# The last tile's second interaction layer in two halves of 64 samples

### Which function is being tuned?

```python
# e: (1024, 39, 16), one row of each table per sample
h = e
for W in (W0, W1):                       # 128 x (39 * 39), then 128 x (39 * 128)
    h = einsum('bfd,bqd,hfq->bhd', e, h, W.reshape(128, 39, -1))
    outs.append(h)
z = sum(concatenate(outs, axis=1), axis=2)          # (1024, 256)
h = relu(concatenate([z, dense_ctx]) @ W_top1 + b_top1)   # 272 -> 512
h = relu(h @ W_top2 + b_top2)                       # 512 -> 256
y = h @ W_top3                                      # 256 -> 1
```

### Which lines change?

For the last tile alone, `layer2` is replaced by `last_layer2`, which does one half of the samples (64 columns) for a range of fields. The first half needs the first two chunks of the tile in `gram`, the second half all four. The first eight fields of the first half stand ahead of the last `sum_d`; the other 31, and then all 39 of the second half, behind it. Every field's weights are used once for each half.

```diff
--- before.py
+++ after.py
@@ -727,6 +727,18 @@
                     last = pe.matmul(top_ps[:, 0:BT], w1_sb[:, f, :], gram[:, f, :], start=(f == 0),
                                      stop=(f == F - 1))
                 last.then_inc(z2_ready, 1)
+
+            def last_layer2(half, fields):
+
+                t = TILES - 1
+                samples = slice(BT // 2 * half, BT // 2 * (half + 1))
+                pe.wait_ge(gram_copied, CHUNKS * t + CHUNKS // 2 * (half + 1))
+                pe.wait_ge(y_copied, t)
+                for f in fields:
+                    last = pe.matmul(top_ps[:, samples], w1_sb[:, f, :], gram[:, f, samples], start=(f == 0),
+                                     stop=(f == F - 1))
+                if half == 1:
+                    last.then_inc(z2_ready, 1)
 
             def top1(t):
                 pe.wait_ge(z1_copied, t + 1)
@@ -916,8 +928,10 @@
                         pe.wait_ge(w1_loaded, 16)
                         pe.wait_ge(top_loaded, 16 * 4)
                     layer2(t - 1)
+            last_layer2(0, range(8))
             sum_d(CHUNKS * TILES - 1)
-            layer2(TILES - 1)
+            last_layer2(0, range(8, F))
+            last_layer2(1, range(F))
             last_top(TILES - 1)
```

### What does the profiler show before the change?

One profiled execution on the slowest core, in us unless ns is written; L12 is line 12 of the kernel. 1 busy time (PEld: TensorE's weight loads), 2 busy tenths in 40 slices (PEclk: granted clock), 3 DMA queues, 4 the chain that ended last, 5 costly groups with the idle time before them and its releaser, 6 DMA issues.

```text
span 436.0 us, 9558 instructions
## 1 busy us (share of the span) xinstructions
PE 417.6 (96%) x4184; PEld 392.0 (90%) x4184; DVE 193.1 (44%) x264; ACT 142.8 (33%) x191; POOL 243.3 (56%) x232
## 2 busy tenths in 40 slices
PE   0999899998999999999999999999999999999987
PEld 0765899698999999999999999999999999999977
DVE  1738663581356514680447324760468135533100
ACT  3464035314331333341332343232334232203211
POOL 5777787787777777787777777777700000000000
PEclk9957889999999999999999999999999999999999
DMA  7952530361163205620373116520460016200000
GB/s 242 383 181 56 164 92 8 99 194 20 40 191 113 56 8 150 185 57 8 80 193 96 33 16 184 146 54 8 126 186 21 2 51 198 80 2 2 2 0 2
DMA packets 20992, 40.62 MB, mean 93 GB/s; under 512 B 8062, under 2 KB 11877, under 8 KB 20822
## 3 DMA queue, kind: packets, MB, share of 16 engines
q1 hardware_dynamic: 13014, 36.71, 27.5%
q0 software_dynamic: 7296, 1.88, 4.5%
q10 hardware_dynamic: 640, 1.42, 0.9%
HBM read 13.62 MB, written 0.00 MB: 31 GB/s over the span
## 4 chain that ended last, share of the span: by engine, by line
PE 74%; POOL 18%; issue 5%; DMA 1%; ACT 1%; DVE 0%; POOLq 0%
PE h1t_ps L685 40%; POOL rows_sb L321 18%; PE top_ps L727 14%; PE gram_ps L717 7%; PE top_ps L744 3%; PE work_ps L781 3%; PE work_ps L800 2%; PE work_ps L792 2%; PE top_ps L737 1%; PE top_ps L736 1%; PE top_ps L751 1%; DMA rows_sb<-tbl,ids_sb 1%; DMA ids_sb<-ids 0%; PE h1t_ps L767 0%; ACT gram L354 0%
## 5 line engine op out<-in xcount | busy, mean ns | idle before, releaser
L321 POOL DMA_INDIRECT rows_sb<-tbl,ids_sb x228 | 243.1, 1066 | 71.8 <-issue 69.2
L685 PE MATMUL h1t_ps<-w_sb,prods 117*128 117x128 f32 x1736 | 214.3, 279 | 1.4 <-DVE prods L553 1.2
L685 PEld LDWEIGHTS h1t_ps<-w_sb,prods 117*128 117x128 f32 x1736 | 202.7, 193 | 6.7 <-issue 3.1
L553 DVE TENSOR_TENSOR prods<-source_sb,x_sb 117x512 f32<-117x512 f32 x64 | 59.1, 957 | 54.5 <-PE h1t_ps L685 42.8
L727 PE MATMUL top_ps<-gram,w_sb 128*128 128x128 f32 x624 | 71.1, 276 | 1.4 <-ACT gram L354 1.4
L727 PEld LDWEIGHTS top_ps<-gram,w_sb 128*128 128x128 f32 x624 | 70.3, 192 | 1.5 <-ACT gram L354 1.5
L553 DVE TENSOR_TENSOR prods<-source_sb 117x1024 f32<-117x1024 f32 x64 | 58.2, 951 | 0.0
L354 ACT ACTIVATE gram<-gram_ps 128x1280 f32<-128x1280 f32 x32 | 39.6, 1236 | 55.2 <-PE gram_ps L717 55.2
L343 ACT ACTIVATE h1t_sb<-h1t_ps 128x512 f32<-128x512 f32 x31 | 18.5, 597 | 97.3 <-PE h1t_ps L685 97.3
L576 DVE TENSOR_TENSOR m_sb<-top_ps,given_m 128x512 f32<-128x512 f32 x7 | 4.8, 692 | 78.1 <-PE top_ps L737 78.1
L717 PE MATMUL gram_ps<-spread,h1t_sb 32*128 32x80 f32 x1024 | 36.3, 278 | 0.7 <-ACT h1t_sb L343 0.7
(11 more groups left out here) (73 smaller groups left out, 268.1 us busy)
## 6 DMA issues: line engine op xcount, KB each, us to landing
source_sb<-x_sb SPq DMA_DIRECT2D x154, 156.0 KB
rows_sb<-tbl,ids_sb POOLq DMA_INDIRECT x228
hot_near<-hot_ids SPq DMA_DIRECT2D x6, 512.0 KB, 3.8
w_sb<-w SPq DMA_DIRECT2D x1, 2496.0 KB, 18.4
source_sb<-x_sb SPq DMA_DIRECT2D x22, 78.0 KB
prods<-hot_ids SPq DMA_DIRECT2D x2, 640.0 KB, 7.8
prods<-hot_ids SPq DMA_DIRECT2D x2, 512.0 KB, 9.2
hot_tab_sb<-hot_tab ACTq DMA_DIRECT2D x1, 644.0 KB, 10.7
```

Source lines behind the costliest of these rows:

```text
L321: pool.indirect_dma_start(rows_sb[t % 2][:, f, :], None, tables[f], bass.IndirectOffsetOnAxis(ap=ids_sb[:, t, f:f + 1], axis=0))\
L553: dve.tensor_tensor(to[0:ROWS, k:k + many, :], part[0:ROWS, low:low + many, :], one.to_broadcast([ROWS, many, CHUNK]), ALU.mult).then_inc( ...
L685: last = pe.matmul(h1t_ps[n % 2][:, g, :], at, w0_sb[0:rows_of(k), k, :], start=(k == 0), stop=(k == NP - 1))
```

### How fast was the old version?

| | before |
|---|---|
| median of 3 runs | 437.9 us |
| the profiled execution's own time | 437.83 us |
| its span in the profile | 436.0 us |
| PE busy | 417.6 us (96%) |
| PE weight loads busy | 392.0 us (90%) |
| DVE / ACT / POOL busy | 193.1 / 142.8 / 243.3 us |
| mean granted TensorE clock | 0.977 of full speed |
| chain that ended last, share on PE | 74% |

### What was predicted before the run?

PE, busy 96% of the span, bounds the kernel: 16 instructions end at 417.9 us, sums over d take 1.07, the other 140 take 8.7, the top starts at 427.65 instead of 429.12, giving 436.4 us, range 435.4 to 437.7.

### Faster or slower?

The edit cost 1.3% of the run time.

| | before | after |
|---|---|---|
| median | 438.24 us (436.78 to 440.77, 4 runs) | 444.44 us (442.35 to 445.11, 4 runs) |
| ratio, 95% interval | | 1.0128 [1.009, 1.0166] |
| the profiled execution's own time | 437.83 us | 444.02 us |
| its span | 436.0 us | 442.2 us |
| PE busy | 417.6 us, 4184 instructions | 424.6 us, 4262 instructions |

A forecast was written before the change was run, and what follows sets the result against it.

The forecast's parts named there:

- PE's two openings: PE's waits for the copies of h1 and of the sums over d, about 0.9 and 1.4 us, 2.3 in all.
- the price of an instruction with 64 moving columns: Last tile's layer 2, 156 instructions: 62 ns each instead of 113, from starts of eight 39-column transposes 61 ns apart.
- 71 ns as a bound: Transposes' 0.57 us of loads without subtracting one load's length; at 71 ns per layer 2 instruction the change gains nothing.
- The prediction's rival: Layer 2 loads hide less behind 64 columns: 85 ns each, layer 13.3 us, kernel about 440.0 us; slower by over 0.5%: 0.06.
- The 16 instructions put ahead of the last sums over d: In the opening behind h1's copy: run from 416.9 to 417.9 us, about when the sums over d started before.
- The second half's wait for the last copy: In layer 2: ends near 420.4 us, long before PE gets there at about 422.8.
- 1.45 were forecast: Tail up to the top layers: they start at 427.65 us instead of 429.12, a gain of 1.45 us, 0.3%.

### Why was the prediction wrong?

**The main cause.** The change makes every weight load of the last tile's second layer twice, and the load, not the number of moving columns, sets what an instruction costs. With 128 x 128 weights an instruction costs 113 ns with 128 moving columns, 112 with 64 and 112 with 32; with 64 weight columns and 64 moving columns it costs 59 ns. So the layer went from 78 x 113 ns = 8.8 us to 156 x 112 ns = 17.5 us, 8.7 us more. PE's two openings, behind the copy of h1 and behind the copy of the sums, gave back 2.3 us. The rest is 6.4 us in the traces and 1.0128 [1.009, 1.0166] in the times, 438.24 to 444.44 us.

**The step that failed.** The term of the sum that was mis-sized is the price of an instruction with 64 moving columns: the prediction took 62 ns, with 71 ns as a bound, and 112 ns were measured. The 62 ns came from transposes elsewhere in the kernel, with 39 rows, 128 weight columns and 39 moving columns, whose loads start 61 ns apart. That was taken as the price of loading 128 weight columns in any instruction. It is not: f32 matmuls of the layer cut to 39 rows still cost 120 ns, cut to 64 rows 121 ns, and with 32 moving columns 112 ns. Why these transposes are cheap stays open. Neither size explains it alone, and that they are transposes does not either: the kernel's other f32 transposes, with 117 weight and 128 moving columns, cost 109 ns each and have loads of 181 ns. A sign was in the trace of the kernel before: the loads of the cheap transposes took 139 ns and those of the layer 192 ns, 53 ns more. The term was too small by 50 ns, times 156 that is 7.8 us, which is nearly all of the distance from the forecast 436.4 us to 444.44.

**The range.** It ended at 437.7 us because 71 ns, at which the change gains nothing, was held for an upper bound. It was not one even for the transposes. The layer's 113 ns were counted from its first start to the start of what follows; counted so, the eight transposes take (402.16 - 401.54) / 8 = 78 ns each:

```profile
401.54 0.69 PE L792 MATMUL work_ps<-ident_sb,x_sb 39*128 39x39 f32 x8
402.16 1.83 PE L685 MATMUL h1t_ps<-w_sb,prods 117*128 117x128 f32 x14
```

The prediction's rival named the right mechanism, loads that are not hidden behind 64 columns, but priced it at 85 ns and 440.0 us, and only 0.06 was given to slower. PE's loads were busy for 90% of the span before the change, a sign that the load might already be as long as the matmul, so that halving the columns would gain nothing.

**The price of a load.** With 128 weight columns the matmuls of these runs cost 112 ns from start to start, with 64 weight columns 59 ns, and with 39 rows in place of 128 they cost 120 ns. On the page "TensorE: Matmul & The Clock Gate" of the Trainium skill, section "LDWEIGHTS (loading the stationary operand)", a load takes its columns divided by 1.2, in ns, and its rows don't matter: 107 ns for 128 columns and 53 for 64. These matmuls agree with that within 5 to 12%. The 61 ns of the 39-row transposes do not, nor do the 33 ns of the sums over d, told below, and there the measurement decides. By that page of the Trainium skill an estimate for the layer is 156 x 107 ns = 16.7 us, where 17.5 were measured.

**What held.** The openings were put at 2.3 us in all. The traces give 15.38 us for the tail before, from the last stretch of layer 1 to the top layers, less 3.23 for that stretch, 1.07 for the sums over d and 8.81 for the layer, which is 2.27. The 16 instructions put ahead of the last sums over d were to fill the first of them and did, though they took 1.82 us and not 1.0, so the sums over d went later by about 1 us relative to layer 1. The second half's wait for the last copy cost nothing. With these eight fields put back behind the sums, the kernel took 446.22 us and its tail 0.81 us more than in the changed kernel, about the length of that opening. And when the loads alone were made cheap, by 64 weight columns, the same order of work shortened the tail by 1.62 us, where 1.45 were forecast: filling the openings works as forecast, and only a cheap load makes it pay.

### What carries over to other kernels?

Before a matmul is split along its moving columns to fill a wait, count the weight loads that this adds, and price each from the same kind of instruction with the same weight columns, rows and type. Here halving the moving columns alone left 112 ns for each of 78 added instructions, 8.7 us for 2.3 us of filled waits; only when the weight columns were halved too did the price halve, to 59 ns.

The same number of weight columns is not enough for a comparison. Weights of 39 x 128 cost 61 ns from load to load in a transpose and 120 ns in a matmul. The sums over d, f32 matmuls with 128 weight columns and 80 moving ones, cost 33 ns for each instruction (32 in 1.07 us). They use 32 rows each, and in the kernel's code these lie in turn in the four quarters of the partitions. No run isolated what makes them cheap, but the 112 to 121 ns were measured on matmuls that follow one another on the same rows.

### What did the runs show that was not expected?

The granted clock is at risk in such a stretch. In the changed kernel it stayed at 1.00, 2.4 GHz, through 15.7 us of 64-column instructions. With both halves behind the last copy there was 0.69 us and then 1.36 us of waiting in the 3 us before the layer. The clock then fell to 0.50, 1.2 GHz, about 2 us into the same instructions, and the four runs took 461.97 to 465.45 us. With the 0.69 us opening behind the copy of h1 alone it did not fall in the profiled execution, and all four runs took 445.81 to 446.56 us. It also fell with no opening at all, no wait standing in PE's row before the fall, once the instructions had 32 moving columns, 64 rows or 39 rows. These were single runs, of 459.0, 459.26 and 459.74 us. At half clock 156 instructions took 31.47 us instead of 17.47, so 14 us hung on it, more than twice the cost of the change. The Trainium skill, in "TensorE: Matmul & The Clock Gate", "What's actually happening", says that the gate goes by how busy PE has been recently. The run with both openings agrees in that waits stood ahead of the fall; the three others fell without one. What decides was not isolated.

Prices of matmul instructions from start to start, all in f32 with 128 weight columns and 125 or 128 rows: 140 ns for 161 moving columns (16 instructions from 32.22 to 34.47 us in the kernel before, at a granted clock of 0.98), 113 ns for 128, 112 ns for 64 and 32. Below 128 moving columns the load decides; at 161 the price has risen with the moving side.

```profile
32.22 2.41 PE L822 MATMUL gram_ps<-hot_tab_sb,prods 125*128 125x161 f32 x16
34.47 1.04 PE L781 MATMUL h1t_ps<-ident_sb,thrice_sb 128*117 128x128 f32 x8
```
